# Attention with relative positions and an eight-expert MLP: a new order of the software pipeline, with the values ahead of PV

### What is the reference?

```python
x = x + attn(layernorm(x))      # x: (16, 256, 128)
x = x + ffn(layernorm(x))

def attn(h):
    q, k, v = (proj(W, b) for W, b in ((Wq, bq), (Wk, bk), (Wv, bv)))   # (B, 16, 256, 8)
    s = einsum('bhld,bhrd->bhlr', q, k) * scale
    dist = clip(arange(L)[None, :] - arange(L)[:, None], -64, 8) + 64
    s = s + einsum('bhld,lrd->bhlr', q, dist_emb[dist]) * scale
    return einsum('bhlr,bhrd->bhld', softmax(s), v).transpose(0, 2, 1, 3).reshape(B, L, H) @ Wo.T + bo

def ffn(x):
    logits = x @ gate_w.T
    sel, rw = argmax(logits), sigmoid(max(logits))
    for e in range(8):
        xs = x * (rw * (sel == e))[:, None]
        out = out + (xs @ w_up[e].T) * silu(xs @ w_gate[e].T) @ w_down[e].T
```

### Which lines change?

- TensorE's loop: `x_turn` of batch i+2 goes between score chunks 14 and 15 of batch i-1. The values of batch i+1 go from behind PV to behind score chunk 15, ahead of the expert and maximum turns and of PV. Maximum chunk 0 of batch i+1 goes ahead of the second half of the gate products. The down product is split into its two tiles, with a maximum chunk between them.
- So that values may go ahead of PV, the value tile VS gets a third buffer, and from batch 3 on the values use the bank MX[0].
- VectorE's loop: LN1 statistics and aggregate go to the front, the hidden masks behind both halves of the XM products.
- GpSimd cuts the 256 query columns of QK16 first and the key columns after that, with a semaphore of its own (s_q16); the flat query write and ScalarE's `spread_queries` wait for the queries alone.
- SyncE loads XF one batch earlier, writes the flat queries ahead of the keys, and loads R of batch 2 ahead of the mask rows of batch 1.
- The prologue: SEL4 is loaded ahead of the distance table under a semaphore of its own; keys come ahead of the relative blocks; the maximum chunks of batch 2 and the score chunks of batch 1 are interleaved evenly.

```diff
@@ -153,7 +153,7 @@
...
         R = [sb(f"R{p}", [P, NH, L // 4, 4], F16) for p in range(3)]
-        VS = [sb(f"VS{p}", [P, NT, NH, QR], F32) for p in range(2)]
+        VS = [sb(f"VS{p}", [P, NT, NH, QR], F32) for p in range(3)]
@@ -317,7 +319,7 @@
...
         def v_bank(bt):
-            return BC if bt.b < 2 else PO
+            return BC if bt.b < 2 else PO if bt.b == 2 else MX[0]
@@ -390,9 +392,9 @@
...
             sp.dma_start(SEL[:], sel).then_inc(s_sel, 16)
+            sp.dma_start(SEL4[:], sel4).then_inc(s_sel4, 16)
             sp.dma_start(TF[:], dist_t).then_inc(s_tab, 16)
             sp.dma_start(BR[:], b_rows).then_inc(s_br, 16)
-            sp.dma_start(SEL4[:], sel4).then_inc(s_sel, 16)
             sp.dma_start(I32[:], ident32).then_inc(s_wld, 16)
@@ -449,7 +451,7 @@
...
-                sp.wait_ge(s_qk16, bt.count(2, 2))
+                sp.wait_ge(s_q16, bt.by(-2).count(2, 2))
                 if bt.b > 3:
@@ -465,19 +467,19 @@
...
             def step_all(trip, u):
-                cur, nxt3 = Batch(trip, u), Batch(trip, u + 3)
+                cur, nxt4 = Batch(trip, u), Batch(trip, u + 4)
                 load_m(cur, (2, 3))
...
                     store(late)
-                if nxt3.there():
-                    load_xf(nxt3)
+                if nxt4.there():
+                    load_xf(nxt4)
                 if cur.there():
...
                 if nxt2.there():
+                    write_flat(nxt2)
                     write_keys(nxt2)
-                    write_flat(nxt2)
                     write_queries(nxt2)
@@ -493,21 +495,22 @@
...
             load_m(x0, range(4))
+            write_flat(x2)
             write_keys(x2)
-            write_flat(x2)
             write_queries(x2)
...
             load_z(x2)
+            load_r(x2)
             load_m(x1, range(4))
-            load_r(x2)
             load_xf(Batch(0, 4))
             load_xb(x1)
+            write_flat(x3)
             write_keys(x3)
-            write_flat(x3)
             write_queries(x3)
...
             load_r(x3)
+            load_xf(Batch(0, 5))
             run(sp, step_all)
@@ -570,6 +573,8 @@
...
                 if n == 0:
+                    if bt.b > 2:
+                        pe.wait_ge(s_v, bt.count(1, 1))
                     pe.wait_ge(s_z[bt.par], bt.half(64, 64))
@@ -676,9 +681,9 @@
...
                 if half == 0:
-                    if bt.by(1).there() and bt.b > 0:
+                    if bt.b == 1:
                         pe.wait_ge(s_v, bt.by(1).count(1, 1))
-                    elif ends(bt):
+                    elif bt.b > 1:
                         pe.wait_ge(s_ot, bt.by(-1).count(2, 1))
@@ -692,7 +697,7 @@
...
                             h = 4 * (2 * half + gg) + j
-                            last = mm(pv_bank(bt, half)[32 * j:32 * j + 32, L * gg:L * gg + L], VS[bt.par][:, rt, h, :],
+                            last = mm(pv_bank(bt, half)[32 * j:32 * j + 32, L * gg:L * gg + L], VS[bt.b % 3][:, rt, h, :],
                                       PT[:, rt, h, :], start=rt == 0, stop=rt == NT - 1,
@@ -703,8 +708,10 @@
...
                     pe.wait_ge(s_rtmp, 6)
-                elif bt.b > 1:
+                elif bt.b == 2:
                     pe.wait_ge(s_ot, bt.by(-2).count(2, 1))
+                elif bt.b > 2:
+                    pe.wait_ge(s_tr, bt.by(-1).count(NCH, NCH - 1))
                 for t in range(NT):
@@ -796,6 +804,16 @@
...
+            def down_half(bt, t):
+
+                if not bt.there():
+                    return
+                if t == 0:
+                    pe.wait_ge(s_hm, bt.count(2, 2))
+                last = down_tile(bt, t)
+                if t == 1:
+                    last.then_inc(s_dn_full, 1)
+
             def down_last(t):
@@ -826,7 +844,7 @@
...
                     if bt.b == 0:
-                        pe.wait_ge(s_sel, 32)
+                        pe.wait_ge(s_sel, 16)
                     pe.wait_ge(s_qk16, bt.count(2, 1 if bt.b == 0 else 2))
@@ -897,17 +915,17 @@
...
                 score_chunk(m1, 14)
+                x_turn(i2)
                 score_chunk(m1, 15)
-                x_turn(i2)
+                values(i1)
                 experts(m2)
...
                 pv(m1, 1)
-                values(i1)
                 gate_up(m2, 0)
                 project_qk(i2)
+                max_chunk(i1, 0)
                 gate_up(m2, 1)
-                max_chunk(i1, 0)
                 max_chunk(i1, 1)
@@ -927,8 +945,9 @@
...
                 score_chunk(i0, 8)
-                down(m2)
+                down_half(m2, 0)
                 max_chunk(i1, 9)
+                down_half(m2, 1)
                 x2_turn(m1)
@@ -948,13 +967,13 @@
...
             queries(x0, 1)
+            keys(x0, 1)
+            keys(x0, 0)
+            keys_far(x0)
             relative_block(x0, 0, 0)
             relative_block(x0, 0, 1)
-            keys(x0, 1)
-            keys(x0, 0)
             relative_block(x0, 0, 2)
             relative_block(x0, 0, 3)
-            keys_far(x0)
             x_turn(x1)
@@ -1014,38 +1033,30 @@
...
             values(x2)
+            max_chunk(x2, 0)
+            max_chunk(x2, 1)
             score_chunk(x1, 0)
+            x_turn(x3)
             score_chunk(x1, 1)
-            x_turn(x3)
+            max_chunk(x2, 2)
             score_chunk(x1, 2)
+            project_qk(x3)
+            max_chunk(x2, 3)
             score_chunk(x1, 3)
-            max_chunk(x2, 0)
-            project_qk(x3)
+            max_chunk(x2, 4)
             project_out(x0)
-            max_chunk(x2, 1)
-            score_chunk(x1, 4)
-            max_chunk(x2, 2)
-            score_chunk(x1, 5)
-            max_chunk(x2, 3)
-            score_chunk(x1, 6)
-            max_chunk(x2, 4)
-            max_chunk(x2, 5)
-            score_chunk(x1, 7)
-            max_chunk(x2, 6)
-            max_chunk(x2, 7)
-            score_chunk(x1, 8)
-            max_chunk(x2, 8)
-            max_chunk(x2, 9)
+            for n in range(4, 9):
+                score_chunk(x1, n)
+                max_chunk(x2, n + 1)
             x2_turn(x0)
-            score_chunk(x1, 9)
-            max_chunk(x2, 10)
-            max_chunk(x2, 11)
-            score_chunk(x1, 10)
+            for n in range(9, 11):
+                score_chunk(x1, n)
+                max_chunk(x2, n + 1)
             logits(x0)
+            score_chunk(x1, 11)
             max_chunk(x2, 12)
-            score_chunk(x1, 11)
+            score_chunk(x1, 12)
             max_chunk(x2, 13)
-            score_chunk(x1, 12)
             max_chunk(x2, 14)
@@ -1147,7 +1158,7 @@
...
                     act.wait_ge(s_qad[1 - bt.par], bt.by(-3).half(32, 32))
-                act.wait_ge(s_qk16, bt.count(2, 2))
+                act.wait_ge(s_q16, bt.by(-2).count(2, 2))
                 copy(QA[:, :, :, 0:L].rearrange("p s a (x z) -> p s a x z", z=4)[:, :, :, :, 0],
@@ -1221,12 +1232,12 @@
...
                     return
-                if bt.b < 2:
-                    act.wait_ge(s_ones, 2)
+                if bt.b < 3:
+                    act.wait_ge(s_ones, (2, 2, 3)[bt.b])
                 act.wait_ge(s_v_full, bt.count(1, 1))
-                if (due := bt.by(-2).count(2, 2)) is not None:
+                if (due := bt.by(-3).count(2, 2)) is not None:
                     act.wait_ge(s_pv_full, due)
-                copy(VS[bt.par][:, :, :, 0:C],
+                copy(VS[bt.b % 3][:, :, :, 0:C],
                      v_bank(bt)[:, 0:NT * D].rearrange("p (t h c) -> p t h c", t=NT, c=C), ACT.Copy).then_inc(s_v, 1)
@@ -1348,8 +1359,8 @@
...
                 exps(i0, 4)
+                spread_queries(i2)
                 exps(i0, 5)
-                spread_queries(i2)
                 exps(i0, 6)
@@ -1395,17 +1406,18 @@
...
             exps(x1, 0)
+            turned_x1(x3)
             exps(x1, 1)
-            turned_x1(x3)
             exps(x1, 2)
-            exps(x1, 3)
             qk(x3)
-            for n in range(4, 9):
+            for n in range(3, 7):
                 exps(x1, n)
             spread_queries(x3)
+            for n in range(7, 10):
+                exps(x1, n)
             turned_x2(x0)
-            for n in range(9, 12):
-                exps(x1, n)
+            exps(x1, 10)
+            exps(x1, 11)
             weight_tanh(x0)
@@ -1856,14 +1868,16 @@
...
                 i3, i1, i0, m1, m2 = [Batch(trip, u + k) for k in (3, 1, 0, -1, -2)]
+                ln1_stats(i3)
                 max_cut(i0)
                 max_scale(i0)
+                ln1_aggregate(i3)
                 masks(m2)
-                hidden_masks(m2)
+                rows_mask(m2, 0)
                 out_turn(m1, 0)
-                rows_mask(m2, 0)
                 out_turn(m1, 1)
                 rows_mask(m2, 1)
+                hidden_masks(m2)
                 out_norm(m1)
@@ -1878,10 +1892,8 @@
...
                 maxima(i1, 5)
-                ln1_stats(i3)
```

(53 more changed lines are left out.)

### Where does the old version spend its time?

One profiled execution on the slowest core, in us unless ns is written; L12 is line 12 of the kernel. 1 busy time (PEld: TensorE's weight loads), 2 busy tenths in 40 slices (PEclk: granted clock), 3 DMA queues, 4 the chain that ended last, 5 costly groups with the idle time before them and its releaser, 6 DMA issues.

```text
span 441.2 us, 18766 instructions
## 1 busy us (share of the span) xinstructions
PE 404.7 (92%) x7827; PEld 353.8 (80%) x7827; DVE 361.7 (82%) x966; ACT 263.5 (60%) x554; POOL 171.3 (39%) x306
## 2 busy tenths in 40 slices
PE   7798879899999999999999999999999999999755
PEld 3787768697989889897979898898979797988624
DVE  4688448789888888898898888888988988989776
ACT  7555636484856748484848567484848484556321
POOL 4469514271635435171616354351717150311010
PEclk9999989999999999999999999999999999999989
DMA  7410664939292937658392919377584829100000
GB/s 235 146 27 21 201 112 155 173 125 215 84 229 58 252 69 235 108 173 168 116 221 87 230 52 253 70 224 120 158 184 145 185 69 234 43 4 14 1 14 25
DMA packets 84276, 57.76 MB, mean 131 GB/s; under 512 B 7776, under 2 KB 76256, under 8 KB 84064
## 3 DMA queue, kind: packets, MB, share of 16 engines
q1 hardware_dynamic: 82848, 56.51, 51.3%
q10 hardware_dynamic: 1344, 0.06, 0.3%
HBM read 31.31 MB, written 24.77 MB: 127 GB/s over the span
## 4 chain that ended last, share of the span: by engine, by line
PE 55%; DVE 30%; issue 7%; ACT 5%; DMA 2%; SPq 1%; POOL 1%; DVEq 0%; POOLq 0%; ACTq 0%
DVE MXR L1703 10%; PE MX L557 9%; PE SC L557 8%; PE MX L563 6%; PE SC L563 6%; DVE XM L1853 5%; DVE MK L1841 4%; PE BA L535 3%; PE BA L537 3%; PE BA L536 3%; ACT PT L1108 2%; DVE OT L1661 2%; DVE MH L1717 2%; PE BB L535 2%; DMA SEL<-in_sel 2%
## 5 line engine op out<-in xcount | busy, mean ns | idle before, releaser
L1703 DVE TRANSPOSE_TENSOR_REDUCE MXR<-MX 128x16 f32<-128x512 f32 x256 | 176.5, 703 | 39.5 <-PE MX L563 35.5
L1108 ACT ACTIVATE PT<-SC 128x512 f32<-128x512 f32 x248 | 142.0, 600 | 34.4 <-PE SC L563 31.2
L557 PE MATMUL MX<-Z,K 128*128 128x128 f16 (+1 forms) x1056 | 103.0, 218 | 9.3 <-DVE MXR L1703 3.6
L557 PE MATMUL SC<-Z,K 128*128 128x128 f16 x992 | 96.2, 217 | 3.1 <-ACT PT L1108 2.8
L557 PEld LDWEIGHTS MX<-Z,K 128*128 128x128 f16 x1056 | 64.9, 98 | 18.1 <-DVE MXR L1703 12.0
L563 PE MATMUL MX<-R,TZ 128*128 128x64 f16 x1354 | 69.5, 192 | 0.0
L557 PEld LDWEIGHTS SC<-Z,K 128*128 128x128 f16 x992 | 62.3, 97 | 7.7 <-ACT PT L1108 6.2
L563 PE MATMUL SC<-R,TZ 128*128 128x64 f16 x1270 | 65.3, 192 | 0.0
L2040 POOL TENSOR_SCALAR OC<-OC 128x256 f16<-128x256 f32 x14 | 5.7, 404 | 135.5 <-DVE OC L1686 135.5
L563 PEld LDWEIGHTS MX<-R,TZ 128*128 128x128 f16 x1354 | 56.6, 97 | 0.0
L563 PEld LDWEIGHTS SC<-R,TZ 128*128 128x128 f16 x1270 | 53.3, 97 | 0.0
(11 more groups left out here) (281 smaller groups left out, 868.0 us busy)
## 6 DMA issues: line engine op xcount, KB each, us to landing
turned_q<-QA SPq DMA_DIRECT2D x28, 512.0 KB, 4.3
R<-turned_q SPq DMA_DIRECT2D x56, 256.0 KB, 5.7
K<-wide_k SPq DMA_DIRECT2D x14, 384.0 KB, 6.6
flat_q<-QK SPq DMA_DIRECT2D x28, 128.0 KB, 2.0
Z<-flat_q SPq DMA_DIRECT2D x56, 64.0 KB, 3.6
wide_k<-QK SPq DMA_DIRECT2D x14, 192.0 KB, 2.0
XF<-in_x SPq DMA_DIRECT2D x16, 128.0 KB, 4.9
XB<-in_x SPq DMA_DIRECT2D x16, 128.0 KB, 4.6
```

The source lines that it names most:

```text
L557: last = mm(o[:, :, split:QR], keys_of, moving[:, :, split:QR], start=g == 0 and not split, stop=g == NG - 1 and not groups, skip_group_ch ...
L1108: copy(PT[:, rt, :, QR * lb:QR * lb + QR], score_bank(bt, n)[:, :].rearrange("p (h l) -> p h l", h=NH), ACT.Exp, scale=SCALE).then_inc(s_e ...
L1703: v.tensor_reduce(MXR[:, rt, :].rearrange("p (j g b) -> p g j b", j=4, b=8)[:, :, :, lb], MX[n % 2][:, :].rearrange("p (h l) -> p h l", l= ...
```

### How fast was the old version?

| | |
|---|---|
| median time | 443.8 us (442.12 to 444.28, 3 runs) |
| profiled execution: its own time, its span | 443.0 us, 441.2 us |
| mean granted TensorE clock | 0.992 |
| TensorE busy | 404.7 us (92%) |
| VectorE busy | 361.7 us (82%) |
| ScalarE busy | 263.5 us (60%) |
| GpSimd busy | 171.3 us (39%) |

### Did it help?

Run time went up by 0.84%.

| | before | after |
|---|---|---|
| median of the comparison | 443.8 us (441.56 to 445.67, 9 runs) | 447.66 us (445.99 to 448.86, 9 runs) |
| ratio, 95% interval | | 1.0084 [1.0057, 1.0111] |
| span of the profiled execution | 441.2 us | 444.8 us |
| mean granted TensorE clock | 0.992 | 0.992 |
| TensorE, VectorE busy | 404.7, 361.7 us | 403.1, 367.6 us |

The kernel became slower by 0.84%. The forecast was 436.1 us, and the time lies outside its range.

What follows compares the result with a forecast made beforehand. TensorE was taken as the loop's limit, busy 26.29 of 27 us, so only gaps could close. Loop, query wait and R load with interleaving gave 443.8 - 4 - 1.2 - 2.5 = 436.1 us, range 431 to 442.

Steps and rivals of the forecast that it cites:

- A gain of 3.7 us ahead of the loop: Prologue: queries wait for the first selection table alone, 1.2 us; earlier R load of batch 2 and even interleaving, 2.5 us.
- A first turn like the others: Loop: first turn not treated apart; 0.3 us net saved a turn, with the LN1 aggregate adding some 0.3 us to VectorE's mask chain.
- The forecast's way to a slower time: Loop and prologue: gate products 0.4 us later every turn, 5 us, SEL4 and distance table hold prologue; 446 us; slower overall 0.11.
- Gaps of 0.26 us ahead of PV, 0.37 us ahead of the gate products and 0.26 us for a maximum bank in every turn: Loop, TensorE: idle time the change could close, about 0.6 us hidden in a 24.3 us turn, 8 us in all.
- Values in front that close the gap ahead of PV: Loop, TensorE: values ahead of PV cover its 0.26 us gap, but set expert turn and mask chain back about 0.5 us.
- A gap for XM that shrinks a little: Loop, ahead of gate products: first XM product no longer behind hidden masks, 0.42 us, and PV copy-out, 0.71 us; gap 0.37 us.
- A chunk ahead of the second gate product that gives VectorE a lead of 1.3 us and closes the gap for a maximum bank: Loop: early maximum chunk gives VectorE its first maximum 1.3 us earlier and should close most of the 0.26 us gap.
- A net of 0.3 us a turn, 4 us: Whole loop: closed gaps less the delays to the mask chain save 0.3 us a turn, 4 us.
- A tail that stays: End of the kernel, behind the loop: no change in time.

### Why was the prediction wrong?

The main cause of the slower time is one input load. The change moved the LayerNorm statistics of the batch three ahead to the head of VectorE's turn, and for the first turn of the loop it issues the rows they read (batch 5) only behind all reads of batch 3. The rows were issued at 73.96 us and landed 7.0 us later; VectorE, which runs its list in order, waited 4.87 us, and with it the masks, XM and TensorE's gate products (3.4 us). The first turn took 27.90 us instead of 24.27 us, 3.6 us more, and the span of the profiled run grew by 3.6 us. With this load alone issued ahead of batch 3's transfers the kernel took 441.97 us, 0.5% less than before the change (ratio 0.995 [0.9923, 0.9977]), where the changed kernel stands at 1.0084 [1.0057, 1.0111]. With the load left late and the statistics back among the maxima it took 440.63 us (0.9928 [0.9903, 0.9954]). Two undoings that share nothing but this wait both remove the loss, and with them the first turn took 24.25 and 24.21 us. Part of what they show beyond the 3.6 us of the first turn is not the load's: the profiled run with the load early also had no low clock in its prologue (2.4 us).

Measured against the forecast of 436.1 us, two steps failed. That the kernel became slower instead of staying near its old time is the first turn: forecast 0.3 us shorter, measured 3.6 us longer. The larger miss, though, is the net gain forecast for the other twelve turns: 0.3 us less in each was forecast, and 0.9 us more over all twelve was measured, a miss of about 4.5 us against 3.9 us in the first turn.

Point by point:

- *A gain of 3.7 us ahead of the loop* (1.2 us for the queries that wait for a smaller table, 2.5 us for the earlier R load and the even interleaving). Right in kind. The first maximum turn came 1.26 us earlier (33.16 us for 34.42 us), as forecast for the first part, and the one that opens the loop 2.26 us earlier (77.33 us for 79.59 us), so the second part gave 1.0 us and not 2.5 us. The kernel before had a stretch of 3.4 us at a clock of 0.50 in its prologue too (from 62.9 us). Against the runs with the new prologue that had one as well the gain is 2.1 to 2.7 us; the four that had none came 4.0 to 4.7 us earlier, which mixes the new order with the clock. Whether the new order makes the low stretch rarer is open. The 2.7 us wait of the first maximum chunk of batch 2 shrank to 0.7 us. A new one of 2.1 us, for the normalised rows from GpSimd (X2N), and one of 0.9 us for the mask rows of batch 1, which the R load had changed places with, took some of it back.
- *A first turn like the others.* This is the step that failed and made the kernel slower. The forecast counted the aggregate in the mask chain as 0.3 us of work and never asked when its input lands. It also took the load order only for what it brings forward (R of batch 2), not for what it puts last (the rows of batch 5). The forecast's way to a slower time, 446 us by a mask chain that is late in every turn, is near the measured number and is not what happened: with the early load the turns, the first too, are 24.25 to 24.33 us but for two of 24.6 and 24.7 us and the shorter last one, and in eleven of them TensorE waits for XM once, for 0.2 us. That way's nearness to the measured time is luck.
- *Gaps of 0.26 us ahead of PV, 0.37 us ahead of the gate products and 0.26 us for a maximum bank in every turn.* Too large. The forecast divided waits of the whole span by 14, and prologue and tail were in them: 2.0 us of the wait for XM and 1.0 us of the one ahead of PV lie in the tail, and 2.7 us of the one for a maximum bank in the prologue. TensorE's waits in the eleven turns from the second on (total us, times, longest) were before

```profile
PE BA L535 <- DVE XM L1853: 2.6, 11, 0.4
PE PO L695 <- issue: 1.9, 11, 0.2
PE MX L557 <- DVE MXR L1703: 0.8, 5, 0.2
```

  and after

```profile
PE SC L557 <- ACT PT L1119: 5.0, 11, 0.5
PE MX L560 <- DVE MXR L1715: 1.7, 11, 0.2
```

  so the three gaps were 0.24, 0.17 and 0.07 us a turn, 0.5 us in all and not 0.9 us.
- *Values in front that close the gap ahead of PV.* Right. It went, and with the values behind PV again the turn grew from 24.32 to 24.55 us.
- *A gap for XM that shrinks a little.* It vanished from the ordinary turn: 2.6 us over 11 turns before, none after. The first XM product no longer stands behind the hidden masks and the first copy-out of PV.
- *A chunk ahead of the second gate product that gives VectorE a lead of 1.3 us and closes the gap for a maximum bank.* Wrong. From its minimum (MN) to the first maximum VectorE now takes 7.60 us instead of 8.52 us, so the lead is 0.92 us. Most of it is not the chunk's: with the chunk behind the gate products again the first maximum came only 0.22 us later. The next item in VectorE's list, the GS product, waits 0.41 us for the gate's exponential, which is 0.33 us later with the chunk ahead of it. The second maximum is 0.34 us earlier than before the change and at the same place with and without the early chunk, and the waits for a maximum bank grew, from 0.8 to 1.7 us over 11 turns. With the chunk behind the gate products again the turn was 24.30 us, the same.
- *A net of 0.3 us a turn, 4 us.* Wrong: the turns behind the first went from 24.26 to 24.32 us, one of 24.67 us came in, and they are 0.9 us longer in all. A new wait of 0.45 us for a score bank stands in nearly each, since ScalarE spreads the queries (1.27 us) one exponential earlier, a move that the forecast did not price. But that wait is not what holds the turn: with the spread put back it vanished, and the turn fell by 0.05 us only, to 24.27 us. With the statistics put back among the maxima the turn was 24.26 us, with this wait still in it. So more than one chain of work limits the turn at nearly the same length, and a gap that is closed comes back as another. The place of the statistics gives back 0.06 us of the 0.23 us that the values save; the rest is open: the split down product, the hidden masks behind XM, the values' new bank and GpSimd's split of the queries were not taken out one by one.
- *A tail that stays.* It is 1.3 us longer in the profiled run. Most of it lies between the masks of the last batch and the first copy of its gate products (MK to GUF): 5.50 us after (429.36 to 434.86 us), 4.32 us before (427.26 to 431.58 us). The clock was 0.50 for the gate products there, after (length; busy us of the five engines; clock):

```profile
432.10:434.70 2.60, 2.59 (x25) 2.60 (x26) 1.67 (x3) 0.00 (x0) 0.00 (x0) 0.50 0.00 0
```

and the same products before:

```profile
429.50:431.70 2.20, 1.50 (x24) 1.35 (x24) 2.20 (x5) 0.00 (x0) 0.00 (x0) 1.00 0.00 0
```

  Both tails have a low stretch, only at different products (before, 0.63 from 424.0 to 426.8 us). The six runs of the experiments have the changed kernel's tail, and it took 47.4 to 48.1 us in them. The one of 47.4 us with both the early load and the late spread had its low stretch as far behind the last mark as the kernel before (30.5 us) and the same wait of 2.0 us for XM, where the changed kernel waits 2.6 us. So the tail varies by up to 0.9 us of these 1.3 us without any change to it, and a cost of the change there is not shown.

### What carries over to other kernels?

Where an instruction moves to the head of an in-order list, ask when its input lands, in the first turn as much as in the steady one, and read the queue in front of its load. A closed gap is a gain only if the engine that sets the turn has no second gap behind it: in this loop, taking away a 0.45 us wait gave 0.05 us, and the order of the values gave 0.23 us. An earlier producer helps only as far as the next item in the consumer's list is ready too. Size a gap of the loop on a stretch of the loop alone: the whole span had 0.9 us of gaps a turn where the turns had 0.5 us.

### What was not expected of the hardware?

A 128 KB load that took 7.0 us from issue to landing behind four 256 KB reads took 2.3 us when it was issued ahead of them (3.3 to 4.0 us in three other runs with it early). And the same late load has two prices: behind a 4.87 us wait of VectorE (3.4 us for TensorE) the granted clock stayed at 1.00 and the turn lost 3.6 us; behind one of 6.64 us (5.0 us for TensorE) it was 0.50 for 4.6 us of products and the turn lost 7.6 us.
